# Expert outputs added with one signal per row tile, and waited for an expert later

**Trace summary.** How to read it: one execution, slowest core, us unless ns; L and a number is a source line. 1 busy time by engine, 2 the same in 40 slices (tenths; PEclk the granted TensorE clock), 3 DMA queues, 4 the chain that set the end, 5 groups by cost and what they waited for, 6 DMA issues and landing times.

```text
span 1501.1 us, 28621 instructions
## 1 busy us (share of the span) xinstructions
PE 1343.1 (89%) x9638; PEld 1313.0 (87%) x9638; DVE 797.1 (53%) x2015; ACT 723.8 (48%) x1567; POOL 467.4 (31%) x526
## 2 busy tenths in 40 slices
PE   6889998999968564389999999999999999999995
PEld 6879998899967564389999999999999999999995
DVE  3478886777768765443544544435434434435431
ACT  3545554888857553333543544434434434434331
POOL 0166765211123777751212112111112111121211
PEclk9999999999998865589999999999999999999998
DMA  8940002000001222233141041030041220310100
GB/s 302 223 96 0 0 0 91 23 0 0 1 16 33 61 53 67 67 107 90 12 131 35 8 142 24 11 134 12 1 144 20 73 84 3 117 40 7 10 10 9
DMA packets 89090, 84.71 MB, mean 56 GB/s; under 512 B 39844, under 2 KB 80224, under 8 KB 88784
## 3 DMA queue, kind: packets, MB, share of 16 engines
q1 hardware_dynamic: 44496, 70.86, 15.0%
q0 software_dynamic: 44544, 13.22, 6.1%
HBM read 56.84 MB, written 32.56 MB: 60 GB/s over the span
## 4 chain that ended last, share of the span: by engine, by line
PE 54%; POOL 5%; issue 4%; DVE 1%; DMA 1%; ACT 0%; POOLq 0%; ACTq 0%; DVEq 0%
PE S L512 7%; PE S L514 7%; PE S L513 7%; PE O L799 6%; PE O L800 6%; PE O L801 6%; PE R L514 5%; PE R L512 5%; PE R L513 5%; POOL xrows L1415 4%; PE X L762 1%; DMA out_h<-ys,tix 1%; POOL rrstd L1430 1%; DVE hm L1323 0%; POOL rstd L450 0%
## 5 line engine op out<-in xcount | busy, mean ns | idle before, releaser
L1449 POOL DMA_INDIRECT out_h<-ys,tix x72 | 154.5, 2146 | 680.0 <-issue 517.2
L1323 DVE TENSOR_TENSOR hm<-gl,S 128x374 f32<-128x374 f32 (+1 forms) x144 | 78.3, 544 | 367.8 <-ACT gl L995 367.7
L799 PE MATMUL O<-wohi,mhi 128*124 128x256 f32 (+3 forms) x792 | 224.7, 284 | 0.0
L800 PE MATMUL O<-wolo,mhi 128*124 128x256 f32 (+3 forms) x792 | 222.4, 281 | 0.0
L801 PE MATMUL O<-wohi,mlo 128*124 128x256 f32 (+3 forms) x792 | 222.3, 281 | 0.0
L512 PE MATMUL S<-gxhi,whi 128*128 128x374 f32 (+3 forms) x576 | 193.9, 337 | 16.7 <-DVE hm L1323 14.7
L514 PE MATMUL S<-gxhi,wlo 128*128 128x374 f32 (+3 forms) x576 | 192.9, 335 | 0.0
L513 PE MATMUL S<-gxlo,whi 128*128 128x374 f32 (+3 forms) x576 | 192.3, 334 | 0.0
L514 PE MATMUL R<-gxhi,wlo 128*128 128x374 f32 (+1 forms) x480 | 159.9, 333 | 0.0
L512 PE MATMUL R<-gxhi,whi 128*128 128x374 f32 (+1 forms) x480 | 159.6, 333 | 0.0
L513 PE MATMUL R<-gxlo,whi 128*128 128x374 f32 (+1 forms) x480 | 159.2, 332 | 0.0
(11 more groups left out here) (231 smaller groups left out, 3326.5 us busy)
## 6 DMA issues: line engine op xcount, KB each, us to landing
wst<-in_w SPq DMA_DIRECT2D x16, 1368.0 KB, 8.8
wost<-in_wo SPq DMA_DIRECT2D x8, 1280.0 KB
xrows<-wst SPq DMA_DIRECT2D x1, 9275.0 KB, 46.8
pst<-in_patches SPq DMA_DIRECT2D x8, 864.0 KB, 4.6
out_h<-h SPq DMA_DIRECT2D x16, 276.0 KB
gr<-xrows SPq DMA_DIRECT2D x16, 258.8 KB
gr<-xrows SPq DMA_DIRECT2D x24, 128.4 KB
gr<-xrows SPq DMA_DIRECT2D x8, 256.7 KB
```

What stands on the lines that cost most here:

```text
L799: nc.tensor.matmul(o, lh, wohi[0:hn, i, :], start=i == 0, stop=False)
L800: nc.tensor.matmul(o, lh, wolo[0:hn, i, :], start=False, stop=False)
L1323: nc.vector.tensor_tensor(hm[i % 2][0:hn, 0:n], gl[i % 2][0:hn, 0:n], banks((S, R)[i % 2], n, hn)[:, 1, :], ALU.mult).then_inc(s["hm_done" ...
L1449: pool.indirect_dma_start(out=out, out_offset=bass.IndirectOffsetOnAxis(tix[j][0:a, t:t + 1], 0), in_=ys[t][0:a, :], in_offset=None, bound ...
```

**Starting point.**

| what | value |
|---|---|
| time, median of 3 runs | 1506.89 us |
| span of the profiled execution | 1501.1 us |
| PE (TensorE matmul) busy | 1343.1 us, 89% |
| DVE / ACT busy | 797.1 us, 53% / 723.8 us, 48% |
| POOL busy | 467.4 us, 31% |
| PE's share of the chain that ended last | 54% |
| L1449 adds into the output | 72, 154.5 us busy, 2146 ns each |
| idle of POOL ahead of them | 680.0 us |

**Computes.**

```python
logits = jnp.einsum('GSM,ME->GSE', x, router_w)
dispatch, combine = _gating_top2(logits, C)          # two different experts per token, capacity C = 140 per group
expert_inputs = jnp.einsum('GSEC,GSM->EGCM', dispatch, x)
layer_w0 = jnp.einsum('EGCM,EMH->EGCH', expert_inputs, w0_kernel)   # M = 256, H = 1368
layer_w1 = jnp.einsum('EGCM,EMH->EGCH', expert_inputs, w1_kernel)
hidden = jax.nn.gelu(layer_w0, approximate=True) * layer_w1
expert_outputs = jnp.einsum('EGCH,EHM->EGCM', hidden, wo_kernel)
out = jnp.einsum('EGCM,GSEC->GSM', expert_outputs, combine)
h = h + out
```

**Modification.** The adds signal one semaphore per row tile position (`added0` to `added2`). GpSimd no longer waits for an add before it starts the next; only ahead of an expert's first add does it wait for all adds of the experts before. `settled` is gone: ScalarE waits, for the buffer `ys[t]`, until the earlier adds of position t have landed, VectorE for those that read `tix[j]`, and SyncE at the end for all three semaphores. The first expert is taken out of the loop on ScalarE, VectorE and GpSimd, since its first waits differ.

```diff
             sp.wait_ge(s["h_out"], 16 * NCH)
-            sp.wait_ge(s["added"], 16 * ST * NJ * E)
+            for t in range(ST):
+                sp.wait_ge(added[t], 16 * NJ * E)
...
                         act.wait_ge(s["meta"], q + 1)
 
-                        act.wait_ge(s["settled"], q * ST + t - ST + 1 + ST * NJ)
+                        if not (fixed(q) and q == 0):
+                            act.wait_ge(added[t], q * 16)
                         nc.scalar.activation(ys[t][0:a, :], ...).then_inc(s["y_sb"], 1)
 
-            with act.Fori(0, E - 1) as e:
+            expert(0, False)
+            with act.Fori(1, E - 1) as e:
                 expert(e, False)
             expert(E - 1, True)
...
-                dve.wait_ge(s["settled"], (e * NJ + j + 1) * ST)
+                if not (fixed(e) and e == 0):
+                    for t in range(ST):
+                        dve.wait_ge(added[t], (e * NJ + j - NJ + 1) * 16)
...
-            with dve.Fori(0, E - 1) as e:
+            expert(0, False)
+            with dve.Fori(1, E - 1) as e:
                 expert(e, False)
             expert(E - 1, True)
...
-            pool.sem_inc(s["settled"], ST * NJ)
             pool.wait_ge(s["h_out"], 16 * NCH)
 
-            def expert(e):
+            def expert(e, first):
                 for j, (_, n) in enumerate(CHUNKS):
+                    q = e * NJ + j
                     for t, (a0, a) in enumerate(slot_tiles(n)):
-                        r = (e * NJ + j) * ST + t
-                        pool.wait_ge(s["y_sb"], r + 1 + ST)
+                        pool.wait_ge(s["y_sb"], q * ST + t + 1 + ST)
+                        if j == 0 and t == 0 and not first:
+                            for before_ in range(ST):
+                                pool.wait_ge(added[before_], e * (NJ * 16))
                         stand_alone(pool)
                         pool.indirect_dma_start(out=out, ...,
-                                                oob_is_err=False, compute_op=ALU.add).then_inc(s["added"], 16)
-                        pool.wait_ge(s["added"], (r + 1) * 16)
-                        pool.sem_inc(s["settled"], 1)
-
-            with pool.Fori(0, E) as e:
-                expert(e)
+                                                oob_is_err=False, compute_op=ALU.add).then_inc(added[t], 16)
+
+            expert(0, True)
+            with pool.Fori(1, E) as e:
+                expert(e, False)
```

More of the change, by code:

```diff
@@ L265, in fusion_kernel @@
         w_load wo_load w_hi w_lo wo_hi wo_lo row0 row1 row2 gx_ps gx_hi gx_lo meta
-        up_ps gl_done hm_done mhi_done mlo_done y_ps y_sb added settled""".split()
+        up_ps gl_done hm_done mhi_done mlo_done y_ps y_sb added0 added1 added2""".split()
         s = {n: sem(n) for n in names}
         scattered = [s["scattered0"], s["scattered1"], s["scattered2"]]
+        added = [s["added0"], s["added1"], s["added2"]]
         patch_loaded, txt_loaded, row_loaded = [s["patch0"], s["patch1"]], [s["txt0"], s["txt1"]], [s["row0"], s["row1"], s["row2"]]
```

**After the run.** New time over old: 0.9837, so faster.

The changed kernel takes 1482.41 us, the median of 4 runs (1480.82 to 1484.42), against 1506.4 us for the kernel before on the same chip: a ratio of 0.9837, 95% interval 0.9816 to 0.9857, or 24.0 us less.

What follows compares the result with a forecast made beforehand. The prediction took TensorE to cover the adds for nearly the whole expert stage, and the last three adds' waits to lengthen the tail. Its sum was 1506.9 - 8.9 = 1498.0 us, range 1495.0 to 1502.5 us.

Steps and rivals of the forecast that it cites:

- taking GpSimd's 72 waits away brings next to nothing inside the stage: 0 to 1 us: Expert stage: adds lie beside TensorE nearly throughout, so dropping GpSimd's waits gains only 0 to 1 us, from ScalarE's copy.
- PE's 3.1 us of waiting: Expert stage from 670 us on: PE waited 3.1 us in all, for VectorE and not for an add.
- The tail: Last three adds: without waits each follows its copy by 1.6 us; the last starts 8.9 us earlier, ending at 1492.2 us.
- The fear that the landings would be serialised: Last three adds: if overlap serialised landings at 7 us each, the end would be near 1498 us, gain only 3 us.
- Taking the first expert out of the loops: Loops of three engines: more straight code outside the tail, put at 0 to 1 us.
- The ways to the other side: Expert stage: adds contend with weight loads, or longer code stalls VectorE or ScalarE; costs 16 us, ending near 1514 us.

**Why the prediction was wrong in size.**

The direction was right, and the time fell below the range: 1482.4 us was measured where 1498.0 us was forecast with a range of 1495.0 to 1502.5 us. The change saved 24.0 us instead of 8.9 us. Below, the stage runs from the start of ScalarE's first copy of expert inputs (`gxhi`) to that of its last copy out of `O`, and the tail from there to the end. The slots of an expert are worked in 3 chunks, so the stage has 24; its first chunk ends with the start of the third copy out of `O`.

**The main cause of the gain** is a wait at the very head of the expert stage. VectorE's first copy of token numbers and gates waited 16.7 us, until 643.1 us, for the counter `settled`. The first raise of that counter stands behind the 96 dispatch scatters in GpSimd's program, although no add had yet been made that VectorE could have had to wait for. PE stood still for 11.6 us behind it, and then ran for about 3 us at a granted clock of 0.50. The changed kernel doesn't have this wait, and PE waits 0.5 us there. With that one wait taken out of the kernel before, and everything else kept, the stage became 12.2 us shorter and the kernel went from 1506.1 to 1492.1 us (ratio 0.9905).

**The step that failed:** "taking GpSimd's 72 waits away brings next to nothing inside the stage: 0 to 1 us". The sum took this term at nothing, and the stage became 16.9 us shorter, from 858.2 to 841.3 us. The prediction argued from PE's 3.1 us of waiting "from 670 us on". The first add starts at 670 us, but the counter that the change removes was first waited for at 626 us, and what PE waited behind it was over at 644 us. Of the adds' own waits the sentence holds: a kernel that kept 69 of the 72, and differed from the one before only by VectorE's first wait, ScalarE's first expert and the waits of the last three adds, had a stage of 841.29 us, the changed kernel one of 841.30 us. What the sentence left out is the other side of the counter, the wait of the engine that reads it.

**The tail** was right in mechanism and size. The forecast was that each of the last three adds follows its own copy by 1.6 us, and that the end comes 8.9 us earlier. The last add started 1.5 us after its copy, and the tail shrank by 9.4 us (18.3 to 8.9). With only those waits gone the kernel took 1495.3 us instead of 1506.1 (ratio 0.9931), with a tail 9.6 us shorter. The fear that the landings would be serialised came to nothing: the last add was done 7.4 us after its start, alone it had taken 7.8 us.

**Taking the first expert out of the loops** was put down as straight code worth 0 to 1 us. It was worth 4.4 us, and the 3.1 us of PE's waiting that the prediction counted, and took for harmless, came from it. ScalarE loaded its function table 7 times, 1.28 us each, at the head of every turn of its loop, and PE waited 0.5 us behind six of the loads; with the first expert outside there is one load. With only ScalarE's first expert taken out, the 23 chunks behind the first went from 806.1 to 801.7 us, the length that they have in the changed kernel too. The timed ratio, 0.9986 (0.9972 to 1.0001), doesn't exclude zero by itself. That the chunks are shortened by 4.4 us where PE's waits add up to 3.1 us isn't broken down further; PE's weight loads had waited 5.0 us there.

**The ways to the other side** didn't occur. From 670 us on PE waits for nothing in the changed kernel, so neither adds beside the loads of weights nor the longer code held it up; only the longest landing of an add grew, from 10.8 to 14.2 us, with no wait of PE behind it.

The parts add up: 12.2 us by VectorE's first wait alone, 4.4 us by ScalarE's first expert and 9.6 us by the last three adds make 26.2 us of the 26.3 us by which stage and tail shrank. This closeness is in part luck, since the first chunk of the stage differs by up to 0.4 us between kernels that have the same wait in it. The front of the profiled execution, before the stage, was 4.2 us longer than that of before. Among six kernels with the same work there it ended between 624.6 and 628.8 us, so this is taken for the scatter of executions; the 24.0 us measured, with 21.5 to 27.7 us by the ratio's interval, allow the whole 26.3 us. Why the front scatters stays open.

**What to carry to other kernels.**

When a diff replaces a semaphore, look up the first wait on the old one as well as the steady ones: a counter that the producer primes in its own program lets the first consumer through only when the producer has got there. Here that was 16.7 us after VectorE was ready. The window of the trace has to begin at that wait, not at the producer's first real signal. Count the table loads of a loop on ScalarE: here its body used Gelu, which the code ahead of it hadn't, and each of its 7 turns paid a load of 1.28 us; with the first turn taken out of the loop one load was left. Waits between DMAs whose results nothing needs at once cost nothing here until the program ends: with 69 of them kept the stage took 841.29 us, without them 841.30 us. At the end two of them put the last three adds 8.7 and 8.0 us apart, where their copies came 3.9 us apart, and the end came 9.6 us sooner without them.

**What the runs showed of the hardware.**

GpSimd's sequencer (POOLq in the rows) ran well ahead of the scatters: the counter behind all 96 was raised at 643.0 us, when 12 scatters, from 643.24 to 659.83 us, were still to start. So a signal written behind scatters in the program came 17 us here before the last of them even started, and said nothing of their having been made.

GpSimd was still busy with dispatch when the first copies of the changed kernel were ready: its first add started at 665.89 us, though the copy for it began at 660.6 us. In the kernel before, whose first such copy came only at 668.96 us, this doesn't show: GpSimd had been idle for 9.4 us when its first add began at 670.45 us. PE didn't wait for it in either.
